# Graph convolution: VectorE in groups of eight tiles, radial products on two halves of TensorE's rows, spilled edges in halves of 61

## The chip, the cores and the metric

One core of one Trainium2 chip runs the whole program. The metric is the device time of one execution in microseconds (us); the median of three executions is given with the lowest and the highest.

## The reference

The inputs are features x of 12,500 nodes (32 numbers each) and 200,000 edges with a source, a destination, a weight and a vector of three. Two blocks are added to x, each on the normalized and rectified x: first twelve message-passing layers, then one equivariant convolution. The change lies in the convolution and in the lists that feed it:

```python
R = jax.nn.relu(abs_distances[:, None] @ w1 + b1) @ w2 + b2
...
Fj = features[src]
...
acc = acc + _NORM[i] * jnp.einsum('euv,ef,evi,ofi->euo', Rb[..., k], Yf, Fb, C)
...
out = out.at[dst].add(msg)
```

Each edge has 64 hidden values of its distance, a radial row made of them by w2 and b2, a product of that row with the features of its source node (8 scalars and 8 vectors of three) and the edge's direction, and the result is added to the destination node. Here the distance is the edge's weight.

## The kernel before, in words

The program first sorts the edges into slots by destination block (100 blocks of 125 nodes) and source: 2,000 tiles of 125 slots. Edges that find no slot are "spilled": they go into lists, one for each destination block, cut in halves of 64 lanes; two halves make a tile. The loop that places list entries (L994 to L1022) runs five turns; VectorE computes rows and POOL stores the records in turn. Then marks are made for the layers, and the twelve layers run. The convolution comes last.

In the convolution a unit is 20 tiles, and two units (a pair, one for each half of the buffers) make one turn of every engine's loop, 50 turns. Ahead of it VectorE mixes w2 and b2 into 448 columns (`w2_mix`, L1232 to L1236): 256 for the scalar products, 192 for the vector ones. The 65th row of `w2_mix` is the bias, and the hidden values have a row of ones against it.

- SP loads the slot records of a unit (`load_rec`, L628) when VectorE has signalled `unit_done` for the buffer half; before the first it waits until VectorE has cleared the buffers (`rec_cleared`).
- POOL then claims the half (L669) and gathers the source nodes' features, one indirect DMA per tile with 125 rows (L741). Spilled tiles take 128 rows (L760).
- ScalarE loads the distances to all 64 hidden rows (`load_far`, L1512, one DMA per unit), computes the hidden layer of a quad, 64x512 (L1518), the marks that say which lane adds into which node (L1534, L1539), and copies the scalar features (L1556).
- TensorE computes the radial rows tile by tile, f32 with 65 rows against 448 columns (`radial_net`, L1845), into four PSUM banks (`radial`), one a tile; `radial_ready` counts pairs of tiles, and a pair's banks are free again when VectorE has counted `radial_used`. Then `add_quad` (L1856) scatters the messages of the quad before with twelve bf16 products of 128 rows.
- VectorE works on a quad, 4 tiles (`quad_step`, L1308): multiply pair 0 (L1299, L1303), project the features of the next quad on the edge frames (three operations, L1272), multiply pair 1, sum the projections (L1282), then reduce the products (L1326, L1332, L1335), two small combinations (L1288, L1293) of the next quad, the coefficients (L1337, L1338), the spreading on the frames (L1339, L1344) and the split of the message in three bf16 parts (L1350, L1351). Operations that need the result of the one ahead wait on a chain semaphore.

The order on TensorE is `radial_net(n + 1)` and then `add_quad(n)`, written out by hand for the ten quads of a pair. Ahead of VectorE's two main loops stand 108 and 54 empty instructions (`engine_nop`).

After the main part come the spilled tiles in three parts of 24. For each, TensorE transposes the distances, ScalarE stores and loads them again in the spread form, and then the quads go as before, with a scatter in two row halves (L1897, rows 0 to 63 for the first half's lanes and 64 to 127 for the second's, three products of each) and an addition by VectorE to each half's block (L1399).

The layer stage is named by the prediction for its products alone: L1728 (products in 32-column groups), L1743 (f32, 128 rows); and the dense step behind it: L1816 and L1832 (f32, 128 rows).

```python
            def radial_net(nth, slot):
                pe.wait_ge(hidden_ready, nth + 1)
                for pair in range(2):
                    pe.wait_ge(radial_used, 2 * nth + pair + 1)
                    for t in (2 * pair, 2 * pair + 1):
                        last = mm(radial[:, t, 0:MIX_S + MIX_V], hidden[:, slot, t * LANES:(t + 1) * LANES], w2_mix[:, :],
                                  start=True, stop=True)
                    last.then_inc(radial_ready, 1)
```

## Time and profile before

| what | value |
|---|---|
| median of 3 executions | 13195.12 us (13193.26 to 13201.28) |
| the profiled execution | 13174.47 us |
| its span in the profile | 13172.8 us |
| mean granted TensorE clock | 0.748 |
| busy over the span | PE 8745.2 us, DVE 9664.0, ACT 3228.8, POOL 4990.4 |

The profile is of one execution; durations are read from it. Times in it count from the start of the span. PE is TensorE's multiplication, PEld its weight loads, DVE is VectorE, ACT ScalarE, POOL GpSimd, SP the engine that issues most DMAs (SPq its queue). The sort and the lists fill about the first 2,900 us, the layers 3,385 to 9,254, the convolution the rest: its main part begins at about 9,306 and the spilled part at about 12,911. A row's bracket says how long the engine had been idle before, and what ended that ("issue" where the profile shows no releaser).

### The profile page before, as it was taken

The page shows a single profiled execution, that of the slowest core. Times are in us where ns is not written, and L with a number is a line of the kernel's source. Part 1 is how long each engine was busy: PE and PEld are TensorE (multiplying, and loading weights), DVE is VectorE, ACT ScalarE, POOL GpSimd, SP SyncE. Part 2 cuts the span into 40 slices and gives each one's busy share as a digit, 9 for nine tenths or more (in the row PEclk, how much of TensorE's full clock was granted, in tenths as well). Part 3 has the DMA queues.
Part 4 walks back from the last instruction along what each step waited for, and adds up shares of the span by engine and source line. Part 5 has one row for each costly group of instructions (what it writes and reads, how often), then busy time and mean ns, then how long its engine had stood idle before and what let it go on. Part 6 is the DMA issues. An engine that isn't in the chain of part 4 may idle for free.

```text
span 13172.8 us, 342919 instructions
## 1 busy us (share of the span) xinstructions
PE 8745.2 (66%) x127966; PEld 5914.9 (45%) x127967; DVE 9664.0 (73%) x22902; ACT 3228.8 (25%) x7830; POOL 4990.4 (38%) x5027
## 2 busy tenths in 40 slices
PE   2444444400567667667667677777799999999995
PEld 1333333300456556556556566566344444444442
DVE  7666666637666666666666666667899999999996
ACT  0000000018221112112111122121333333333332
POOL 3666666610111111111111111111566666666662
PEclk9999999985788778778788788788555555555555
DMA  4000000027545345345345346445111111111111
GB/s 149 21 21 20 21 21 21 21 106 290 181 136 175 116 132 173 114 132 171 120 133 167 117 145 176 129 144 155 33 33 32 31 31 31 31 33 32 31 31 18
DMA packets 589888, 1210.19 MB, mean 92 GB/s; under 512 B 174306, under 2 KB 204223, under 8 KB 578983
## 3 DMA queue, kind: packets, MB, share of 16 engines
q1 hardware_dynamic: 433688, 1057.84, 24.2%
q0 software_dynamic: 146832, 68.64, 5.7%
q10 hardware_dynamic: 8348, 67.94, 2.1%
q8 instruction: 906, 14.84, 0.4%
q14 instruction: 114, 0.93, 0.0%
HBM read 1051.25 MB, written 140.48 MB: 90 GB/s over the span
## 4 chain that ended last, share of the span: by engine, by line
PE 31%; DVE 21%; issue 17%; another core or an unknown queue 5%; DMA 3%; DVEq 1%; ACT 1%; POOL 1%; SPq 0%; POOLq 0%; ACTq 0%
PE psum L1728 9%; PE psum L1760 8%; PE psum L1743 6%; DVE space L1303 4%; PE psum L1845 4%; DVE space L1335 2%; DMA space<-src_rows 2%; DVE space L1272 2%; DVE space L1344 1%; DVE space L1339 1%; PE psum L1805 1%; PE psum L1832 1%; DVE space L1350 1%; DVE space L1299 1%
## 5 line engine op out<-in xcount | busy, mean ns | idle before, releaser
L1845 PE MATMUL psum<-w_mix,space 65*128 65x448 f32 x4144 | 3283.5, 974 | 375.4 <-DVE space L1303 246.5
L669 POOL TENSOR_TENSOR claim_out<-claim_in 128x1 f32<-128x1 f32 x443 | 95.8, 216 | 6732.3 <-DMA table<-space 2714.8
L741 POOL DMA_INDIRECT space<-feature_table,space x2000 | 2412.0, 1206 | 617.9 <-issue 617.9
L1091 DVE TENSOR_TENSOR space<-psum,space 128x320 f32<-128x320 f32 x2400 | 1065.0, 485 | 1671.9 <-PE psum L1743 1647.3
L1845 PEld LDWEIGHTS psum<-w_mix,space 65*128 65x128 f32 x4144 | 1305.4, 330 | 1711.1 <-issue 1426.8
L1486 ACT ACTIVATE space<-psum 128x375 f32<-128x375 f32 x2400 | 950.4, 435 | 3851.3 <-PE psum L1728 3043.0
L1760 PE MATMUL psum<-space 128*128 128x96 bf16 x24000 | 1437.5, 213 | 362.9 <-issue 304.8
L678 POOL DMA_INDIRECT slots<-space x1568 | 1508.0, 962 | 449.7 <-issue 411.2
L1728 PE MATMUL psum<-space 128*32 128x125 fp8e4 x72000 | 1471.8, 230 | 262.4 <-issue 256.2
L1760 PEld LDWEIGHTS psum<-space 128*128 128x128 fp8e4 x24000 | 1180.1, 100 | 582.4 <-issue 470.6
L1728 PEld LDWEIGHTS psum<-space 128*32 128x32 bf16 x72000 | 1159.2, 101 | 569.9 <-issue 564.6
L1743 PE MATMUL psum<-identity,space 128*128 128x128 f32 x6000 | 963.4, 296 | 474.2 <-ACT space L1486 360.9
L1668 PE MATMUL psum<-space 128*128 128x100 bf16 x1568 | 295.0, 278 | 1281.5 <-DVE space L911 1023.1
L1101 DVE TENSOR_TENSOR space<-space 128x320 f32<-128x320 f32 x2400 | 1061.4, 483 | 0.0
L1097 DVE TENSOR_TENSOR space<-space 128x320 f32<-128x320 f32 x2400 | 1058.9, 482 | 0.0
L1518 ACT ACTIVATE space<-space,b_col,w_col 64x512 f32<-64x512 f32 x518 | 420.7, 813 | 2157.2 <-PE psum L1845 1848.5
L724 POOL DMA_INDIRECT space<-table,space x864 | 842.9, 976 | 268.2 <-issue 265.6
L1743 PEld LDWEIGHTS psum<-identity,space 128*128 128x128 f32 x6000 | 699.2, 151 | 525.3 <-ACT space L1486 391.1
L1668 PEld LDWEIGHTS psum<-space 128*128 128x128 bf16 x1568 | 198.5, 134 | 1371.7 <-DVE space L911 1079.6
L1436 ACT ACTIVATE space<-psum 100x400 bf16<-100x400 f32 x392 | 198.1, 505 | 2314.1 <-remote 1549.8
L1299 DVE TENSOR_TENSOR space<-psum,space 128x512 f32<-128x512 f32 x1036 | 707.1, 683 | 55.8 <-PE psum L1845 32.7
L1534 ACT ACTIVATE space<-columns,space 128x128 bf16<-128x128 f32 x2072 | 655.5, 387 | 95.8 <-issue 76.3
(274 smaller groups left out, 11838.6 us busy)
## 6 DMA issues: line engine op xcount, KB each, us to landing
space<-marks SPq DMA_DIRECT2D x2400, 320.0 KB
space<-src_rows SPq DMA_DIRECT2D x102, 640.0 KB, 4.6
marks<-space SPq DMA_DIRECT2D x100, 640.0 KB, 3.2
space<-distances ACTq DMA_DIRECT2D x100, 640.0 KB
space<-block_ids SPq DMA_DIRECT2D x198, 200.0 KB
slots<-space SPq DMA_DIRECT2D x82, 448.0 KB, 9.8
space<-feature_table,space POOLq DMA_INDIRECT x2072
slots<-space POOLq DMA_INDIRECT x1608, 2.1
```

The source lines that it names most:

```text
L678: g.indirect_dma_start(out=slots, out_offset=bass.IndirectOffsetOnAxis(ap=stage_row[:, s, c:c + 1], axis=0), in_=stage[:, s, c, :], in_off ...
L724: g.indirect_dma_start(out=spill_rows[:, t, :], out_offset=None, in_=table, in_offset=bass.IndirectOffsetOnAxis(ap=spill_rec[:, t, 0:1].bi ...
L741: g.indirect_dma_start(out=gathered_rows[0:SLOTS, half, t, :], out_offset=None, in_=feature_table, in_offset=bass.IndirectOffsetOnAxis(ap= ...
L1091: v.tensor_tensor(row[:, half, :], slots_of_unit[:, half, :], slot_w[:, bass.ds(at * UNIT_TILES + k * HALF_TILES, HALF_TILES)].rearrange(" ...
L1097: v.tensor_tensor(left[:, half, :], row[:, half, :], tops[0][:, half, :], ALU.subtract).then_inc(left_split, 1)
L1101: v.tensor_tensor(least[:, half, :], left[:, half, :], tops[1][:, half, :], ALU.subtract).then_inc(least_split, 1)
L1299: v.tensor_tensor(prod_s[:, at, :, :], radial[:, at, 0:MIX_S].rearrange("p t (u j) -> p t u j", j=2 * U), z[:, :, 0:2, :].rearrange("p t ( ...
L1486: a.activation(to[:, s0:s1, :, :], pair_picked[:, bank, 0:(s1 - s0) * PICK_COLS].rearrange("p (k c r) -> p k c r", k=s1 - s0, r=CAP), ACT.Copy
L1728: last = mm(pair_picked[D * g:D * (g + 1), bank, (s - s0) * PICK_COLS:(s - s0 + 1) * PICK_COLS], parts[:, q * SRC_PER_TILE + s, c, :], cel ...
L1743: last = nc.tensor.transpose(slots_of_unit[:, c * LANE_GROUPS:(c + 1) * LANE_GROUPS, :].rearrange("p t d -> p (t d)"), picked[:, q % 2, c, ...
L1760: last = mm(unit_sums[:, t // SUMS_PER_BANK, to:to + PARTS * D], mark_ring[:, q % RING, 1, t * LANES:(t + 1) * LANES], message_halves[:, q ...
L1845: last = mm(radial[:, t, 0:MIX_S + MIX_V], hidden[:, slot, t * LANES:(t + 1) * LANES], w2_mix[:, :], start=True, stop=True)
```

## The change

- VectorE takes groups of eight tiles (`group_step`); a pair of units is five groups, and 250 groups make the main part. The multiplies stay on pairs of tiles, four pairs a group, two operations each, and the PSUM banks stay four. Projected features and messages have three buffers of eight tiles in place of two of four. Unit hand-overs are signalled after groups 2 and 4.
- TensorE computes pairs of tiles: the bias first, by two bf16 products of 3 rows (the bias is split in three bf16 parts), then two f32 products of 64 rows, the odd tile on rows 64 to 127 with a copy of the weights there. The order is the second quad of a group, the first quad of the next, and then the scatter of the group.
- ScalarE computes the hidden layer on 128 rows x 256 in place of 64 x 512; distances are loaded by two DMAs a unit, and scalars are copied once a group.
- Ahead of the convolution VectorE splits the bias in five chained operations, and SP places it and the second copy of the weights by three DMAs, ahead of the first records.
- Spilled halves hold 61 edges: lists are divided by 61 (a chain of operations in place of a shift), gathers take 125 rows, and the rows from 96 on are cleared once.
- The empty instructions ahead of VectorE's loops are gone.

```diff
-    HALF = LANES // 2
+    HALF, HALF_EDGES = LANES // 2, 61
+    GATHERED = HALF + HALF_EDGES
...
+    GROUP = 2 * QUAD
+    GROUP_PAIRS = GROUP // 2
+    PAIR_GROUPS = 2 * UNIT_TILES // GROUP
+    BUFFER_OF = (0, 1, 0, 1, 2)
...
+            sp.wait_ge(bias_split, 5)
+            for lower in (0, HIDDEN):
+                sp.dma_start(bias_bf[lower:lower + PARTS, :], bias_parts).then_inc(weights_spread, 16)
+            sp.dma_start(w2_mix[HIDDEN:2 * HIDDEN, :], w2_mix[0:HIDDEN, :]).then_inc(weights_spread, 16)
             sp.wait_ge(rec_cleared, 4)
...
             list_step = Chain(dve, "list_steps")
-            LIST_STEPS = 2 * 3 + 8
+            LIST_STEPS = 2 * 3 + 18
...
+            dve.wait_ge(list_free, turns + 1)
+            step(v.memset(spill_rows[96:LANES, :, :], 0.0))
...
+            dve.wait_ge(wide_ready, 2)
+            v.tensor_copy(bias_parts[:, 0, :], tops[0]).then_inc(bias_split, 1)
+            dve.wait_ge(bias_split, 1)
+            v.tensor_tensor(bias_words[:, 0, :], bias, bias_parts[:, 0, :], ALU.subtract).then_inc(bias_split, 1)
...
-            def quad_step(kind, i, q8, ahead):
+            def group_step(kind, i, g, ahead):
...
-                multiply(kind, nth, q8, 0)
+                multiply(kind, nth, g, 0)
+                multiply(kind, nth, g, 1)
                 if ahead:
-                    framed_ready = project(kind, i + (q8 + 1) // kind.quads, nxt)
-                multiply(kind, nth, q8, 1)
+                    framed_ready = project(kind, i + (g + 1) // kind.groups, nxt)
+                multiply(kind, nth, g, 2)
                 if ahead:
                     summed = project_sums(kind, nxt, framed_ready)
-                dve.wait_ge(radial_used, 2 * nth + 4)
+                multiply(kind, nth, g, 3)
+                if ahead:
+                    plus = project_plus(kind, nxt, summed)
+                dve.wait_ge(radial_used, GROUP_PAIRS * nth + GROUP_PAIRS + 2)
...
             first_project(Main, 0)
-            for _ in range(108):
-                v.engine_nop()
...
-            def radial_net(nth, slot):
+            def radial_pair(nth, slot, pair):
                 pe.wait_ge(hidden_ready, nth + 1)
+                pe.wait_ge(radial_used, 2 * nth + pair + 1)
+                for odd in range(2):
+                    mm(radial[:, 2 * pair + odd, 0:MIX_S + MIX_V], ones_bf[odd * HIDDEN:odd * HIDDEN + PARTS, :],
+                       bias_bf[odd * HIDDEN:odd * HIDDEN + PARTS, :], start=True, stop=False)
+                for odd in range(2):
+                    last = mm(radial[:, 2 * pair + odd, 0:MIX_S + MIX_V],
+                              hidden[odd * HIDDEN:(odd + 1) * HIDDEN, slot, pair * LANES:(pair + 1) * LANES],
+                              w2_mix[odd * HIDDEN:(odd + 1) * HIDDEN, :], start=False, stop=True)
+                last.then_inc(radial_ready, 1)
...
-                    for q8 in range(PAIR_QUADS):
-                        nth = (j * CHUNK_PAIRS + m) * PAIR_QUADS + q8
-                        net(nth + 1, q8 + 1)
-                        add_quad(nth, q8)
+                    for g in range(PAIR_GROUPS):
+                        nth = (j * CHUNK_PAIRS + m) * PAIR_GROUPS + g
+                        second_quad(nth)
+                        first_quad(nth + 1)
+                        add_group(nth, g)
...
-                a.activation(hidden[0:HIDDEN, slot, :], far, ACT.Relu, bias=b1_col[:, 0:1], scale=w1_col[:, 0:1]
+                a.activation(hidden[:, slot, :], far, ACT.Relu, bias=b1_col[:, 0:1], scale=w1_col[:, 0:1]
```

## Rows read from the trace of the kernel before

**Rows 1.** Windows, steady convolution: us, then busy (count) per engine, PEclk, DMA, GB/s.
```profile
10500.00:11500.00 1000.00, 928.45 (x2786) 413.56 (x2785) 974.51 (x2648) 396.28 (x977) 675.60 (x584) 0.50 0.18 32
```
**Rows 2.** Groups by line, 10000 to 12500 us: busy us, mean ns | idle before, ended by.
```profile
L1845 PE MATMUL psum<-w_mix,space 65*128 65x448 f32 x2783 | 2206.1, 974 | 175.9 <-DVE space L1303 141.4 <-issue 34.0 <-ACT space L1518 0.6
L741 POOL DMA_INDIRECT space<-feature_table,space x1394 | 1681.6, 1206 | 431.1 <-issue 431.1
...
L1299 DVE TENSOR_TENSOR space<-psum,space 128x512 f32<-128x512 f32 x696 | 475.0, 682 | 13.3 <-PE psum L1845 10.0 <-issue 2.9
...
L1303 DVE TENSOR_TENSOR space<-psum,space 128x384 f32<-128x384 f32 x696 | 379.5, 545 | 0.0
```
**Rows 3.** Timeline of one quad: start us, us, engine, line, operation [idle before, releaser].
```profile
10505.20 0.68 DVE L1299 TENSOR_TENSOR space<-psum,space 128x512 f32<-128x512 f32 x1
...
10505.44 0.53 PE L1856 MATMUL psum<-space 128*128 128x32 bf16 x12
...
10505.80 0.55 DVE L1303 TENSOR_TENSOR space<-psum,space 128x384 f32<-128x384 f32 x1
...
10506.26 0.58 DVE L1272 TENSOR_TENSOR space<-space 128x96 f32<-128x96 f32 x3
...
10506.40 6.34 PE L1845 MATMUL psum<-w_mix,space 65*128 65x448 f32 x8 [0.43 <-DVE space L1303]
...
10507.37 0.55 DVE L1303 TENSOR_TENSOR space<-psum,space 128x384 f32<-128x384 f32 x1
...
10507.83 0.44 DVE L1282 TENSOR_REDUCE space<-space 128x96 f32<-128x288 f32 x1
...
10508.19 0.94 DVE L1326 TENSOR_REDUCE space<-space 128x96 f32<-128x768 f32 x1
...
10509.05 0.18 DVE L1288 TENSOR_TENSOR space<-space 128x32 f32<-128x32 f32 x1
...
10511.76 0.29 DVE L1350 TENSOR_TENSOR space<-space 128x128 f32<-128x128 f32 x1
10512.08 0.37 DVE L1351 TENSOR_TENSOR space<-space 128x128 f32<-128x128 f32 x1
...
10512.37 0.68 DVE L1299 TENSOR_TENSOR space<-psum,space 128x512 f32<-128x512 f32 x1
```
**Rows 4.** Timeline around the start of the spilled part: first radial products from a stop.
```profile
12890.82 0.94 POOL L760 DMA_INDIRECT space<-feature_table,space  x1 [0.30 <-issue]
...
12919.72 12.31 PE L1845 MATMUL psum<-w_mix,space 65*128 65x448 f32 x16 [8.87 <-ACT space L1518]
...
12923.10 0.69 DVE L1299 TENSOR_TENSOR space<-psum,space 128x512 f32<-128x512 f32 x1 [10.31 <-PE psum L1845]
...
12926.09 0.69 DVE L1299 TENSOR_TENSOR space<-psum,space 128x512 f32<-128x512 f32 x1 [1.33 <-PE psum L1845]
```
**Rows 5.** Timeline, spilled part: the scatter in two row halves.
```profile
13045.81 0.51 PE L1897 MATMUL psum<-space 64*128 64x32 bf16 x24
```
**Rows 6.** Timeline, layer stage: weight loads where the shape of the products changes.
```profile
6004.15 0.86 PEld L1728 LDWEIGHTS psum<-space 128*32 128x32 bf16 x60 [0.17 <-issue]
```
**Rows 7.** Timeline: a unit's records loaded, and its first gather.
```profile
10526.31 0.26 SPq L628 DMA_DIRECT2D space<-slots  x1
...
10530.12 1.19 POOL L741 DMA_INDIRECT space<-feature_table,space  x1 [0.58 <-issue]
```
**Rows 8.** Timeline: VectorE's first multiply of the convolution.
```profile
9305.79 0.69 DVE L1299 TENSOR_TENSOR space<-psum,space 128x512 f32<-128x512 f32 x1 [5.31 <-issue]
```
**Rows 9.** Timeline, list stage: two chained operations of eight elements.
```profile
2766.40 0.17 DVE L1016 SCALAR_TENSOR_TENSOR space<-space 128x8 f32<-128x8 f32 x1
2766.60 0.17 DVE L1018 TENSOR_SCALAR space<-space 128x8 f32<-128x8 f32 x1
```
**Rows 10.** Timeline, dense step behind the layers: eight f32 products of 128 rows, twice.
```profile
9238.20 1.81 PE L1832 MATMUL psum<-weights,space 128*128 x8
...
9242.07 1.00 PE L1832 MATMUL psum<-weights,space 128*128 x8
```

More of the change, by code:

```diff
@@ L1212, in _ @@
             norm_relu(1).then_inc(wide_ready, 1)
-            step(v.memset(hidden[HIDDEN:HIDDEN + 1, :, :], 1.0))
             v.memset(rec[:, :, :, 0:1], 0.0).then_inc(rec_cleared, 1)
@@ L1261, in frames_of @@
-            def frames_of(kind, q8):
-                return kind.recs(q8)[:, :, FRAME:FRAME + 9].rearrange("p t (f k) -> p t f k", k=3)
-            def project(kind, i, q8):
-                vec = kind.rows(q8)[:, :, U:D].rearrange("p t (v k) -> p t v k", k=3)
-                if kind is Main and q8 % QUADS == 0:
-                    dve.wait_ge(rec_loaded[q8 // QUADS], 16 * i + 16)
-                if kind is Over and q8 == 0:
+                chain, groups, first_group, first_turn = conv_step, PAIR_GROUPS, 0, 0
@@ new lines, in _, with frames_of, project @@
+                row_of, rec_of = row_tiles, rec_tiles
+            class Over:
+                chain, groups, first_group, first_turn = over_step, SPILL_GROUPS, MAIN_GROUPS, UNIT_PAIRS
+                row_of, rec_of = spill_rows, spill_rec
+            def frames_of(kind, g):
+                return kind.rec_of[:, g * GROUP:(g + 1) * GROUP, FRAME:FRAME + 9].rearrange("p t (f k) -> p t f k", k=3)
+            def project(kind, i, g):
+                vec = kind.row_of[:, g * GROUP:(g + 1) * GROUP, U:D].rearrange("p t (v k) -> p t v k", k=3)
+                if kind is Main and g in (0, 2):
+                    dve.wait_ge(rec_loaded[g // 2], 16 * i + 16)
+                if kind is Over and g == 0:
@@ L1328, in quad_step @@
                 if ahead:
[L1329 removed]
+                    minus = project_minus(kind, nxt, plus)
                 if kind is Main:
@@ L1332, in quad_step @@
                 scalars = chain.mark(v.tensor_reduce(row[:, :, 0:U], prod_s[:, :, 0:U, :], AX, ALU.add))
-                if ahead:
-                    minus = project_minus(kind, nxt, plus)
                 v.tensor_reduce(coefs[:, :, :, 0], prod_s[:, :, U:2 * U, :], AX, ALU.add)
@@ L1524, in main_small, with mark_lanes @@
                 if q == 0:
-                    act.wait_ge(far_loaded[half], 16 * i + 16)
-                small_layer(nth, q8 % 2, far_rows[:, half, q * QUAD * LANES:(q + 1) * QUAD * LANES],
+                    act.wait_ge(far_loaded[half], 32 * i + 32)
+                small_layer(nth, q8 % 2, far_rows[:, half, q * QUAD // 2 * LANES:(q + 1) * QUAD // 2 * LANES],
                             isinstance(nth, int) and nth < 2)
-            def mark_lanes(nth, q8, recs, first):
+            def mark_lanes(nth, q8, recs, first, groups):
                 gap, at = (q8 % 2) * QUAD, (q8 % MARK_RING) * QUAD
@@ L1836, in _ @@
                 pe.wait_ge(biased, layer * OUTS + OUTS)
-            pe.wait_ge(wide_ready, 2)
-            def radial_net(nth, slot):
+            pe.wait_ge(weights_spread, 16 * 3)
+            def radial_pair(nth, slot, pair):
                 pe.wait_ge(hidden_ready, nth + 1)
-                for pair in range(2):
-                    pe.wait_ge(radial_used, 2 * nth + pair + 1)
-                    for t in (2 * pair, 2 * pair + 1):
-                        last = mm(radial[:, t, 0:MIX_S + MIX_V], hidden[:, slot, t * LANES:(t + 1) * LANES], w2_mix[:, :],
-                                  start=True, stop=True)
-                    last.then_inc(radial_ready, 1)
@@ L1851, in add_quad, with first_quad, second_quad, add_group @@
+                last.then_inc(radial_ready, 1)
+            def first_quad(group):
+                for pair in range(2):
+                    radial_pair(2 * group, 0, pair)
+            def second_quad(group):
+                for pair in range(2):
+                    radial_pair(2 * group + 1, 1, pair)
+            def add_group(nth, g):
+                pe.wait_ge(lanes_marked, 2 * nth + 2)
                 pe.wait_ge(messages_ready, nth + 1)
-                for t in range(QUAD):
-                    tile = (q8 % QUADS) * QUAD + t
+                for t in range(GROUP):
+                    tile = (g * GROUP + t) % UNIT_TILES
+                    ring = ((2 * g + t // QUAD) % MARK_RING) * QUAD + t % QUAD
@@ L1854, in add_quad @@
                     to = (tile % SUM_BLOCKS) * D
                     for c in range(PARTS):
-                        last = mm(conv_sums[:, tile // SUM_BLOCKS, to:to + D], lane_marks[:, (q8 % MARK_RING) * QUAD + t, :],
-                                  edge_halves[:, (q8 % 2) * QUAD + t, c, :, 1], start=False, stop=True,
+                        last = mm(conv_sums[:, tile // SUM_BLOCKS, to:to + D], lane_marks[:, ring, :],
+                                  edge_halves[:, BUFFER_OF[g] * GROUP + t, c, :, 1], start=False, stop=True,
```

353 lines of the change are left out of this document (195 added, 158 removed).

## The prediction

> **What bounds the kernel now.** I read the windows of the trace first, then the lines of the convolution, then its timeline, quad by quad. In a steady millisecond of the convolution [rows 1] VectorE is busy 974.5 us of 1,000 and TensorE 928.5: two engines nearly full, at a granted TensorE clock of 0.50 (the 1.2 GHz level). The groups by line [rows 2] tell which of them sets the pace: in 2,500 us the first multiply (L1299) stood waiting 10.0 us on TensorE, while the radial product (L1845) stood 141.4 us on VectorE's L1303. So VectorE sets the time and TensorE follows close behind. The timeline of one quad [rows 3] gives the period: L1299 starts at 10505.20 and again at 10512.37, 7.17 us. Over the 2,500 us there are 696 of these multiplies, two a quad [rows 2]: 7.18 us a quad with the loop's longer ones, 71.8 for the ten of a pair of units, **14.36 us for eight tiles now**. POOL's gathers (1,206 ns each, 1.495 us apart) fill 60 of those 71.8 us [rows 2], and POOL waits for a load the rest.
>
> TensorE fills four PSUM banks a quad. It starts at 10506.40, 0.05 us after the second multiply (ending at 10506.35) gives two banks back, and eight passes of .745 us run 6.34 us [rows 3]. Per tile that is two passes, because f32 is done in two.
>
> **VectorE with eight tiles at once.** The elements are the same. Of a quad's 19 operations the four multiplies stay on pairs of tiles; the other 15 are issued once for eight tiles where they were issued twice. What an operation costs beyond its elements: from L1303 (384 elements, next start .46 us later) to L1326 (768, .86 later) is 1.04 ns an element, which leaves .06 us fixed [rows 3]. 15 x .06 = .90 us. An operation that waits for the one ahead of it pays about .13 more: L1350 (128 elements) to L1351 takes .32 where 128 elements cost .19 [rows 3]; four such waits go, .52 us. Sum 1.42, and the loop's back edge still comes once per pair. **A group of eight would take about 12.9 us if nothing waited**, 1.46 less than two quads; x 250 groups = 365 us. That is the most that the change can give by VectorE alone.
>
> **TensorE's part.** The four banks hold two pairs of tiles, a group needs four, so pairs 2 and 3 can only be computed after multiplies 0 and 1 of the same group have been read. This is new: before, a quad's whole rest lay between. A multiply of a pair takes 1.06 us (10505.20 to 10506.26) and the projection of eight tiles, three operations of 192 elements, .81. So multiply 2 would come 2 x 1.06 + .81 = 2.93 us into the group, multiply 3 1.72 later (1.06 and one reduction of 576 elements, .66). TensorE can start at about 1.24: the second multiply ends at 1.15, and the scatter of the group before (24 products, twice the 12 of .48 to .53 us [rows 3]) ends at about 1.24. With P the time from there to pair 2 and Q that from one pair to the next, VectorE waits P - 1.69 and then Q - 1.72, in all P + Q - 3.41 a group. **The change pays only while that is under 1.46, P + Q under 4.87.**
>
> P from a cold start [rows 4]: TensorE starts at 12919.72, VectorE's multiply at 12923.10: 3.38 us for two tiles of two passes, 4 x .745 plus .40 of first weight load and tail; the second pair follows 2.99 later. Now the bias is two bf16 products of three rows, and the two tiles lie on rows 0 to 63 and 64 to 127.
> - Do the halves run side by side? The one place in the trace with such pairs is the spilled scatter: 24 products of 64 rows took .51 us [rows 5], as long as 12 of 128 rows [rows 3]. They do there, in bf16. So a pair of tiles is two pass times, 1.49, not four. Bound above: no overlap, four passes.
> - The bias: one pass of 448 columns, half of an f32 tile's .745 x 2 cycles, .37 side by side. Two in a row is the upper bound.
> - The products now change between 3, 64 and 128 rows. Where the layers go from 128-row f32 weights to products in 32-column groups, the weight loader idles .17 us [rows 6], of which some .09 is not hidden, at full clock. I take .09 per change; the bounds are 0 (only the row count changes, not the columns) and .18 (the same at half clock).
>
> P = .40 + .37 + 1.49 + .09 = 2.35; Q = .37 + 1.49 + .16 of weight load + 2 x .09 = 2.20. P + Q = 4.55, waits 1.14, **a group 14.04 us: .32 less than now, -80 us over 250**.
>
> The Trainium skill, in "TensorE: Matmul & The Clock Gate" (Part 3, packing small matmuls), says that matmuls start and end in program order. The rows above speak against it here: with strict order (three products on one half, then three on the other) the 24 would take 16 slots, and they take 12. By that rule the two f32 passes of one half would hold back the other half, and the time would be that of the rival "in order" below.
>
> "TensorEngine Tiling (Array Packing)" in the Trainium skill says under Key Properties that a change of the tiling mode drains the engine, which speaks against bias products of three rows ahead of products of 64. The row of .17 agrees that there is a price; by the rule with nothing hidden, the sum is that of the rival "dear changes".
>
> **The rest.** POOL: a unit's rows were handed over at 10526.31 and its first gather came at 10530.12 [rows 7], 3.8 us; eight gathers x 1.495 less one and 2.35 of landing make 16.6 us to the first group's rows, wanted at T + 3.0 = 17.0 for a group of T = 14. Cover .4 us; without it, the price is what is lacking, once per pair of units (50). The far loads now write 128 partitions in pieces of 512 B; ScalarE, whose layer is now 128x256 in place of 64x512, is busy 396 of 1,000 us [rows 1] and hides both.
>
> Start of the convolution: VectorE stood 5.31 us in 108 nops [rows 8] that go. Against that, the load of the first records now stands in SP's queue behind three more DMAs and the wait for the bias split (five chained operations, some +5), eight gathers come before the first projection instead of four (+6), and group 1's rows come 12 us after group 0's while VectorE asks 3 us after (+9 before it falls into step). Net +13, from 0 to +25. The second nops (54) give 2.7 back.
>
> List of spilled edges: ten chained operations more in each of five turns, .20 us each [rows 9], on the path since the list is built by VectorE and POOL in turn: +10, and +2 once; the clearing of the spill rows, 2304 elements x 1.04 ns, +2.4. Halves of 61 instead of 64 give four halves more, still one turn. The spilled part: nine groups at 1.4 less, about -13, its gathers of 125 rows at 1.21 instead of .94 us [rows 2, 4] and the longer first wait give some back: -10, from -20 to +15. Sum of the rest: 10 + 2 + 2.4 + 13 - 2.7 - 10 = **+15**.
>
> 13,174.5 (the profiled execution) - 80 + 15 = 13,109.5. The median of the runs, 13,195.1, stands 20.6 above that execution; the forecast is for the median: **13,130 us**.
>
> **Rivals.**
> 1. Cheap changes: no price for a change of rows. P = 2.10, Q = 1.87, waits .56, group 13.46: -225, POOL's cover gone (+10): about 12,995. For: the products keep all 128 columns. Against: [rows 6].
> 2. Dear changes, .18 each: P = 2.44, Q = 2.38, group 14.31: -12, with the rest 13,198: no change.
> 3. Full clock: TensorE's clock rises since it works less. The layers' f32 products of 128 rows rose from 1.81 to 1.00 us per eight in that stage [rows 10]. Passes halve, no wait is left, group 12.9, POOL short .7 per pair: -365 + 35 + 15: about 12,880. Against: [rows 1], 0.50 with the engine full; in rows times passes its work stays the same.
> 4. Slower, **the halves don't overlap in f32**: P = .40 + 2 x .37 + 4 x .745 = 4.1, Q = 3.7; waits 4.4, group 17.3, +740: about 13,950. It decides from P + Q = 4.87 on. For: no f32 product of 64 rows is in the trace, and f32 streams at half rate. Against: [rows 5].
> 5. Slower, in order: half 1 starts with half 0's last pass. One pass more per pair: P = 3.1, Q = 2.95, group 15.5, +295: about 13,505.
> 6. Gathers late: groups wait for rows each pair, +2 us x 50 on the likeliest: about 13,230. A second turn of spilled edges would be worse and needs over 144 halves.
>
> **How the numbers follow.** Likeliest case .28, cheap changes .22, dear .12, full clock .08, no overlap .13, in order .08, late gathers .06, anything else .03. Under 0.2% (26 us) a measurement can't tell this kernel from no change. Faster: .28 + .22 + .08 less .05 for the likeliest with a price over .14: .53. Same: dear and a part of the likeliest, .15. Slower .32. Range 12,870 (full clock) to 13,520 (in order); outside are no overlap and part of the rest, under 2 in 10. The likeliest alone spans 12,995 to 13,198 by the bounds of the change's price.
>
> **What would show it.** Right: the multiply of pair 2 waits .6 us on TensorE and that of pair 3 .5, group period near 14.0 and back-to-back pairs 2.2 apart at clock 0.50; VectorE busy under 93%. Wrong: pair starts 3 or 3.7 apart (order, no overlap), a clock of 1.0, waits of VectorE on gathers, or a period near 12.9. If the period is right and the time is not, look at the start of the convolution and the list.

## The result, and the profile after

| | before | after |
|---|---|---|
| median of 8 executions, same chip | 13199.56 us (13193.26 to 13223.72) | 12898.7 us (12889.29 to 12944.88) |
| profiled execution, its span | 13174.47, 13172.8 us | 12902.74, 12901.1 us |

The ratio is 0.9774 (95% interval 0.9761 to 0.9786): 301 us less, where 65 had been forecast. The two profiled executions differ by 272; the table cuts their traces into stages by the starts of VectorE's operations: the first layer's split of the features (3377.81 before, L1181), the clearing of the records ahead of the convolution (L1260 after), the first multiply of the convolution (L1347), the 1000th.

| stage, us | before | after | difference | forecast |
|---|---|---|---|---|
| sort, lists, marks | 3377.8 | 3400.9 | +23 | +14 |
| the twelve layers | 5905.5 | 5681.6 | **-224** | **0** |
| clearing to the first multiply | 22.4 | 30.3 | +8 | +10 (with group 1) |
| main part, to multiply 1000 | 3598.4 | 3515.2 | -83 | -80 |
| spilled part | 268.6 | 273.2 | +5 | -10 |

The convolution did what was forecast. The larger part of the gain came in a stage to which the forecast gave no term.

**The convolution.** Windows of after, as [rows 1]:

```profile
10500.00:11500.00 1000.00, 673.85 (x3414) 216.78 (x3412) 909.45 (x1635) 368.61 (x917) 699.85 (x597) 0.58 0.19 32
```

Lines of after, 10000 to 12500 us, as [rows 2]:

```profile
L772 POOL DMA_INDIRECT space<-feature_table,space x1420 | 1728.4, 1217 | 424.8 <-issue 420.9 <-DMA space<-slots 4.0
...
L1347 DVE TENSOR_TENSOR space<-psum,space 128x512 f32<-128x512 f32 x711 | 487.9, 686 | 168.9 <-PE psum L1901 131.8 <-issue 35.6
...
L1320 DVE TENSOR_TENSOR space<-space 128x192 f32<-128x192 f32 x534 | 158.6, 350 | 20.0 <-DMA space<-feature_table,space 20.0
```

Timeline of after, as [rows 3]: the last group of a pair of units, in which VectorE projects the features of the next pair's first group (L1320), and then the start of that group:

```profile
10510.64 0.68 DVE L1347 TENSOR_TENSOR space<-psum,space 128x512 f32<-128x512 f32 x1
...
10510.87 0.81 PE L1922 MATMUL psum<-space 128*128 128x32 bf16 x24 [3.87 <-DVE space L1401]
...
10511.85 0.55 PE L1898 MATMUL psum<-space,ones_bf 3*128 3x448 bf16 x2 [0.17 <-DVE space L1351]
...
10512.33 1.86 PE L1901 MATMUL psum<-w_mix,space 64*128 64x448 f32 x4
10513.31 0.95 DVE L1320 TENSOR_TENSOR space<-space 128x192 f32<-128x192 f32 x3 [0.46 <-DMA space<-feature_table,space]
...
10514.12 0.55 PE L1898 MATMUL psum<-space,ones_bf 3*128 3x448 bf16 x2
10514.24 0.69 DVE L1347 TENSOR_TENSOR space<-psum,space 128x512 f32<-128x512 f32 x1
...
10516.40 0.10 PEld L1898 LDWEIGHTS psum<-space,ones_bf 3*128 3x128 bf16 x2 [1.29 <-DVE space L1351]
...
10516.52 0.69 DVE L1347 TENSOR_TENSOR space<-psum,space 128x512 f32<-128x512 f32 x1 [0.47 <-PE psum L1901]
...
10528.13 0.55 PE L1898 MATMUL psum<-space,ones_bf 3*128 3x448 bf16 x2 [0.56 <-DVE space L1351]
...
10530.53 0.69 DVE L1347 TENSOR_TENSOR space<-psum,space 128x512 f32<-128x512 f32 x1 [0.59 <-PE psum L1901]
```

VectorE is no longer full (909 of 1,000 us, 974.5 in [rows 1]). From TensorE's start at 10511.85 to the multiply of pair 2 at 10514.24 it takes 2.39 us (P, forecast 2.35), and from there to that of pair 3 2.28 (Q, forecast 2.20). In this group VectorE itself comes late to pair 2, since its rows do; in the next one P is 2.40 (10528.13, 10530.53), and the multiply stands .59 us on TensorE. The four f32 passes of a pair of tiles run 1.86 us; eight with 65 rows, each alone in the array, took 6.34 [rows 3], so four 3.17.

**The layers.** First the kernel before, timeline around one batch of eight gathers of spilled rows (POOL, L724):

```profile
4983.75 0.96 POOL L724 DMA_INDIRECT space<-table,space  x1 [0.34 <-issue]
...
4985.02 1.06 POOL L724 DMA_INDIRECT space<-table,space  x1 [0.30 <-issue]
4985.03 0.28 PE L1728 MATMUL psum<-space 128*32 128x125 fp8e4 x4 [0.46 <-issue]
...
4986.53 0.27 PE L1728 MATMUL psum<-space 128*32 128x125 fp8e4 x4 [0.47 <-issue]
...
4987.27 0.27 PE L1728 MATMUL psum<-space 128*32 128x125 fp8e4 x4 [0.47 <-issue]
...
4992.63 0.94 POOL L724 DMA_INDIRECT space<-table,space  x1 [0.30 <-issue]
...
4995.29 0.39 ACT L1486 ACTIVATE space<-psum 128x250 f32<-128x250 f32 x1 [5.29 <-remote]
...
4997.32 0.89 DVE L1091 TENSOR_TENSOR space<-psum,space 128x320 f32<-128x320 f32 x2 [10.85 <-PE psum L1743]
```

While the gathers start 1.25 us apart, TensorE's products come in fours with some .47 us of idle "issue" between, and VectorE stands 10.85 us. The same stage in the kernel after:

```profile
4940.41 1.21 POOL L755 DMA_INDIRECT space<-table,space  x1 [0.18 <-issue]
...
4943.72 1.02 PE L1782 MATMUL psum<-space 128*32 128x125 fp8e4 x48
4943.97 1.20 POOL L755 DMA_INDIRECT space<-table,space  x1 [0.30 <-issue]
4944.05 0.89 DVE L1137 TENSOR_TENSOR space<-psum,space 128x320 f32<-128x320 f32 x2 [1.47 <-PE psum L1797]
...
4950.67 0.27 PE L1782 MATMUL psum<-space 128*32 128x125 fp8e4 x3 [0.44 <-issue]
...
4950.92 0.89 DVE L1137 TENSOR_TENSOR space<-psum,space 128x320 f32<-128x320 f32 x2 [4.38 <-remote]
```

The gathers now take 125 rows and 1.2 us each, mostly start 1.5 us apart, and 48 products run in one piece beside them. The stall is weaker, not gone: later in the batch products still come in threes. The waits between 4000 and 8600 us, before and then after, say the same: in total, times, longest.

```profile
DVE space L1091 <- PE psum L1743: 1313.9, 450, 13.7
```

```profile
DVE space L1137 <- PE psum L1797: 1056.9, 443, 6.8
```

### The profile page after: what moved, and what is told of

It is laid out like the page before. It is cut to its first block, busy times and chain, and to the rows that moved or that the text cites. A ratio compares the mean times of both kernels' runs of the same rounds, so it can differ in the third digit from the quotient of the medians.

```text
span 12901.1 us, 340699 instructions
## 1 busy us (share of the span) xinstructions
PE 7829.1 (61%) x130038; PEld 5214.8 (40%) x130039; DVE 9371.2 (73%) x19079; ACT 3103.5 (24%) x7571; POOL 5268.9 (41%) x5027
## 4 chain that ended last, share of the span: by engine, by line
PE 37%; DVE 16%; issue 15%; POOL 3%; DMA 3%; another core or an unknown queue 2%; ACT 1%; DVEq 1%; SPq 0%; POOLq 0%; ACTq 0%
PE psum L1782 10%; PE psum L1814 9%; PE psum L1901 6%; PE psum L1797 6%; POOL space L772 2%; DVE space L1383 2%; PE psum L1898 2%; DVE space L1351 2%; DMA space<-src_rows 2%; DVE space L1382 2%; PE psum L1886 1%; PE psum L1859 1%; DVE space L1387 1%; DVE space L1394 1%
## 5 line engine op out<-in xcount | busy, mean ns | idle before, releaser
L1901 PE MATMUL psum<-w_mix,space 64*128 64x448 f32 x4144 | 1820.7, 975 | 0.0
L1782 PE MATMUL psum<-space 128*32 128x125 fp8e4 x72000 | 1544.1, 231 | 306.8 <-issue 294.3
L1814 PE MATMUL psum<-space 128*128 128x96 bf16 x24000 | 1388.0, 212 | 222.9 <-issue 155.2
L755 POOL DMA_INDIRECT space<-table,space x864 | 1062.2, 1229 | 278.2 <-issue 278.2
L1347 DVE TENSOR_TENSOR space<-psum,space 128x512 f32<-128x512 f32 x1036 | 710.9, 686 | 263.4 <-PE psum L1901 212.9
L1922 PE MATMUL psum<-space 128*128 128x32 bf16 x6000 | 200.4, 188 | 1087.9 <-DVE space L1401 963.3
L1722 PEld LDWEIGHTS psum<-space 128*128 128x128 bf16 x1568 | 198.1, 134 | 1374.7 <-DVE space L942 1082.6
L1922 PEld LDWEIGHTS psum<-space 128*128 128x128 bf16 x6000 | 180.9, 104 | 1366.9 <-issue 1356.1
```

The lines of the kernel that those rows point to most:

```text
L755: g.indirect_dma_start(out=spill_rows[0:GATHERED, t, :], out_offset=None, in_=table, in_offset=bass.IndirectOffsetOnAxis(ap=spill_rec[0:GA ...
L1347: v.tensor_tensor(prod_s[:, at, :, :], radial[:, bank, 0:MIX_S].rearrange("p t (u j) -> p t u j", j=2 * U), z[:, :, 0:2, :].rearrange("p t ...
L1782: last = mm(pair_picked[D * g:D * (g + 1), bank, (s - s0) * PICK_COLS:(s - s0 + 1) * PICK_COLS], parts[:, q * SRC_PER_TILE + s, c, :], cel ...
L1814: last = mm(unit_sums[:, t // SUMS_PER_BANK, to:to + PARTS * D], mark_ring[:, q % RING, 1, t * LANES:(t + 1) * LANES], message_halves[:, q ...
L1901: last = mm(radial[:, 2 * pair + odd, 0:MIX_S + MIX_V], hidden[odd * HIDDEN:(odd + 1) * HIDDEN, slot, pair * LANES:(pair + 1) * LANES], w2 ...
```

## The experiments

A kernel that ran once has one time. The chips differ by up to 0.7% in the kernel before, whose median on the same chip stands with each. "Layers" and "main" are the stages of the table above; the gap is the median from the start of one layer gather to the next of its batch.

### Is it the layers' gather?

```diff
a128 (on after)
-  out=spill_rows[0:GATHERED, t, :] ... ap=spill_rec[0:GATHERED, t, 0:1]
+  out=spill_rows[0:LANES, t, :] ... ap=spill_rec[0:LANES, t, 0:1]
b125 (on before)
-  out=spill_rows[:, t, :] ... ap=spill_rec[:, t, 0:1]
+  out=spill_rows[0:125, t, :] ... ap=spill_rec[0:125, t, 0:1]
```

> The changed kernel, but the gathers of the spilled edges in the layers (L755) take 128 rows again, as before; halves of 61, the convolution and all else as changed. What is to be explained: the layers' stage (first split of the features to the table of the convolution) took 5904 us before and 5682 us after, 223 us less, though only these gathers changed there. Theory G (the gathers' form does it): layers back to about 5900 us, whole time about 12,899 + 220 = 13,120; TensorE again stands in fours of products during the gathers. Rival L (something else than the gathers: the place of the buffers, the lists' order, the clock): layers stay near 5680 us, whole time near 12,900.

> The kernel before, but the layers' gathers of spilled edges take 125 rows in place of 128 (and the rows from 96 on are cleared once); the edges in lanes 125 to 127 of a spilled tile are left out of the layers. Nothing of the convolution is changed. Theory G: layers 5904 - 222 = about 5680 us, whole time about 13,199 - 220 = 12,980. Rival L: no change, 13,200.

On one chip, where before took 13277.99: a128 took 13226.51, ratio 0.9968 (0.9957 to 0.9978), layers 5993. b125 took 13026.24, ratio 0.9816 (0.98 to 0.9833), layers 5784; the layers are read from its profiled execution, at 13095.99 the longest of five. Three rows fewer in the layers' gather alone make some 250 us in either kernel (13277.99 less 13026.24 in the one, 0.9968 against 0.9774 in the other); without them the rest of the change is worth 0.3%.

### Rows, packets or pace?

Three things change with the 125 rows: the number of rows, how the DMA records cut them (128 rows: 16 packets of 1,024 B; 125 rows: 5 of 3,200 and 11 of 100), and the pace, since POOL takes longer over them.

```diff
a126, a127 (on after)
-  spill_rows[0:GATHERED, ...
+  spill_rows[0:LANES - 2, ...        (a127: LANES - 1)
a128paced, a128paced2 (on a128), b_paced (on before), behind each gather of the layers
+  for _ in range(6):                 (a128paced2, b_paced: 26)
+      g.engine_nop()
a_unit128 (on a128), ahead of each gather of a batch but the first
+  pool.wait_ge(unit_added, units + RING + t)
```

> The changed kernel with 126 rows in the layers' gathers. In the DMA records a gather of 128 rows is 16 data packets of 1024 B, one of 8 rows for each DMA engine, and a gather of 125 rows is 5 data packets of 3200 B (25 rows) and 11 of 100 B. Theory P (the number of data packets counts, as each keeps an engine from serving others): 126 is 14 packets of 9 rows, so nearly as dear as 128: layers 5850 to 5900 us, whole time 13,070 to 13,120. Rival S (any form that is not 128 is good, or fewer rows are): layers about 5680, whole time 12,900.

> The changed kernel with 128 rows in the layers' gathers and six empty instructions on POOL behind each, so that gathers start further apart than the 1.26 us of before, nearer to the 1.5 us of 125 rows. Rival R (the pace does it: 125-row gathers take POOL 1.23 us where 128-row ones take 0.98): most of the gain comes back, layers 5680 to 5750. Theory P (packets): the layers stay at 5880 us or more, as every gather costs the same and the batch only lasts longer.

> The changed kernel with 127 rows in the layers' gathers. Theory P (data packets): 125 rows go as 5 packets of 25 rows, 126 cost nearly as much as 128 (layers 5978 against 5993 us on one chip, where 125 rows in the kernel before gave 5784); 127 has no divisor up to 16, so one data packet of 127 rows is left: layers as short as with 125 rows or shorter, by 0 to 100 us, unless POOL takes much longer to write such a gather. Rival N (the fewer rows, the better; or a number other than 125 is bad): layers near those of 126, some 200 us longer than with 125.

> 128 rows in the layers' gathers with 26 empty instructions on POOL behind each; six had moved the starts from 1.25 to 1.31 us apart, so these should give about 1.5, the pace of 125 rows. Rival R (pace): layers some 200 us shorter than with 128 rows unpaced. Theory P: no shorter, and rather 20 to 60 us longer, since a batch lasts longer (six empty instructions: 6037 against 5993 us).

> The changed kernel with 128 rows in the layers' gathers, each held until TensorE has finished one more unit, so that they start some 2.9 us apart all through a layer instead of in batches of eight. Measured so far, starts within a batch and layers: 128 rows 1.25 us 5993, 126 rows 1.30 us 5978, 128 rows 1.73 us 5419, 127 rows 2.9 us 5297. Theory R (how close the gathers follow one another decides, not their form): layers 5230 to 5320 us though these are 128-row gathers. Rival P (the packets of 127 rows are the better form, the pace is not all): layers at 5400 or more. After the last runs theory P has nothing for it but that pair.

> The kernel before with 26 empty POOL instructions behind each gather of the layers and nothing else changed (its gathers keep 128 rows; they start some 1.73 us apart in place of 1.25). Theory R: the layers fall by as much as they did in the kernel after with the same edit (there 5,993 at 1.25 us and 5,419 at 1.73), so to about 5,400 from 5,906, and the whole to about 12,680, below the kernel after, without any part of the change. Rival: the gain hangs on something else that the change moved (the spill lists of 61, the order of the stage), and then the layers stay at 5,780 or more, as with 125 rows at 1.51 us.

| kernel | rows | gap, us | layers, us | time, us | before on that chip |
|---|---|---|---|---|---|
| before | 128 | 1.25 | 5906 | 13199.56 | |
| a128 | 128 | 1.25 | 5993 | 13226.51 | 13277.99 |
| a126 | 126 | 1.30 | 5978 | 13204.22 | 13277.99 |
| a128paced | 128 | 1.31 | 6037 | 13266.94 | 13277.99 |
| b125 | 125 | 1.51 | 5784 | 13026.24 | 13277.99 |
| after | 125 | 1.51 | 5682 | 12898.7 | 13199.56 |
| a128paced2 | 128 | 1.73 | 5419 | 12630.61 | 13240.2 |
| b_paced | 128 | 1.74 | 5463 | 12728.3 | 13295.3 |
| a127 | 127 | 2.90 | 5297 | 12526.52 | 13240.2 |
| a_unit128 | 128 | 3.46 | 5318 | 12558.84 | 13250.38 |

The row count falls first: 126 rows are as slow as 128. The packets seemed to hold after that run, since 126 rows come in 14 even ones. a127 does not part packets from pace: by the DMA records its data come in 4 packets a gather (three of 4,096 B, one of 3,968), not in the one that was expected and fewer than with 125 rows, but its gathers are also the dearest of all for POOL and 2.90 us apart. Its layers are the shortest:

```profile
L755 POOL DMA_INDIRECT space<-table,space x758 | 1984.2, 2618 | 694.8 <-issue 643.4 <-PE psum L1814 51.3
```

a128paced did not reach a pace of its own (1.31 us) and told nothing. What ends the packets are 128 rows in their 16 packets at other paces: a128paced2, 1.73 us apart, gives the layers back at 5419, and a_unit128, 3.46 apart, at 5318. **The pace decides.** Kernels with the same gap scatter: the eight here with 125 rows and 1.51 us have layers of 5657 (a_early) to 5793 us (a_conv128p). Beyond that scatter the time falls as the gap grows. b_paced closes it: 26 empty POOL instructions in the kernel before, and nothing of the change, are worth 567 us, more than the whole change. In its waits over the same window VectorE stands 933.4 us on TensorE, 5.6 at most, where before had 1313.9 and 13.7:

```profile
DVE space L1093 <- PE psum L1745: 933.4, 512, 5.6
```

TensorE's clock has a part in this. In before the five f32 products of L1743 take .73 us at 4980.28, where the granted clock is 1.00 (2.4 GHz), and 1.33 at 4995.73, behind the batch in which TensorE's products came in fours; there it is .50 (1.2 GHz). Over 4000 to 8600 us it is .81 in before and .87 in b_paced:

```profile
4000.00:8600.00 4600.00, 3247.17 (x85205) 2735.11 (x85203) 2979.37 (x6316) 895.01 (x2034) 704.08 (x786) 0.81 0.48 143
```

```profile
4000.00:8600.00 4600.00, 3479.60 (x92629) 2932.59 (x92639) 3236.78 (x6861) 981.43 (x2210) 777.75 (x849) 0.87 0.52 155
```

How much of the gain is the clock and how much the stops themselves was not parted. In after it is .82, so there the clock gives little.

### The same in the convolution

```diff
a_conv128 (on after)
-  out=gathered_rows[0:SLOTS, half, t, :] ... ap=rec[0:SLOTS, half, t, 0:1]
+  out=gathered_rows[:, half, t, :] ... ap=rec[:, half, t, 0:1]
a_conv128p (on a_conv128), behind each of these gathers
+  for _ in range(16):
+      g.engine_nop()
```

> The changed kernel with 128 rows in the gathers of the convolution (L772), so that they too start 1.25 us apart; the layers' gathers stay at 125 rows. In the layers TensorE gets its products in fours while gathers run 1.25 us apart, and there it loads instructions all the time (700 packets of 16 KB in 4,600 us); in the convolution's loop it loads none (2 packets in 2,500 us). Theory I (close gathers starve the supply of instructions): the convolution's products are not stretched, main part 3515 or up to 30 less as rows come earlier; only the last, unrolled pair of units may get slower. Rival M (close gathers disturb TensorE's operands or results anywhere): f32 products no longer .745 apart, main part 3,650 or more.

> The kernel after with the convolution's gathers in 128 rows, as in the run that took 14,174 us, but with 16 empty POOL instructions behind each gather, so that they start some 1.5 us apart in place of 1.25. Theory R (pace: gathers too close together hold up TensorE's signals, whatever their rows): VectorE's long waits on radial_ready go, and the first to the 1000th multiply takes 3,515 to 3,560 us (after 3,515), the whole about 12,910 to 12,960. Rival F (form: a gather of 128 rows, in packets of 1,024 B, does it at any pace): the long waits stay once per pair and the stage takes over 4,300 us, the whole over 13,700.

a_conv128 took 14173.95 (before 13234.08), main part 4803: neither theory as put. Its timeline, with the gathers 1.25 us apart:

```profile
10528.34 0.94 POOL L772 DMA_INDIRECT space<-feature_table,space  x1 [0.30 <-issue]
...
10528.44 1.86 PE L1901 MATMUL psum<-w_mix,space 64*128 64x448 f32 x4
10529.59 0.95 POOL L772 DMA_INDIRECT space<-feature_table,space  x1 [0.31 <-issue]
...
10537.10 0.95 POOL L772 DMA_INDIRECT space<-feature_table,space  x1 [0.30 <-issue]
10541.54 0.69 DVE L1347 TENSOR_TENSOR space<-psum,space 128x512 f32<-128x512 f32 x1 [14.06 <-remote]
10541.62 0.60 ACT L1567 ACTIVATE space<-space,b_col,w_col 128x256 f32<-128x256 f32 x1 [14.91 <-remote]
```

The products are as fast as ever (1.86 us a pair) and end at 10530.30. VectorE and ScalarE need nothing but their count of `radial_ready`, and resume only at 10541.5, 4.4 us after the last gather began. The trace's semaphore events put the counts for the products that ended at 10528.02 and 10530.30 at 10541.52 and 10541.60; in after, 919 of 922 recorded counts come 0.02 to 0.03 us behind an end. So by the record the products run on in time and their signal comes late. The ends of products are modelled in the profile, so a late writing of the results would look the same. Here it took a run of gathers: they follow 1.25 us apart from 10513.29 on, and the counts at 10516.36, 10517.61 and 10518.94 still came at once. The waits of a_conv128 between 10000 and 12500 us:

```profile
ACT space L1567 <- remote: 856.3, 52, 19.9
DVE space L1347 <- remote: 732.2, 52, 14.5
```

a_conv128p has the same 128 rows 1.52 us apart. Main part 3532, in 13016.22 us (before 13295.3); neither wait is among its long ones, and the multiply waits for TensorE's products again, little more than in after (131.8 us above):

```profile
DVE space L1349 <- PE psum L1903: 162.8, 263, 1.6
```

The form does not do it; the pace does, here too.

### The terms of the convolution

```diff
a_onehalf: both tiles of a pair on rows 0 to 63
-  hidden[odd * HIDDEN:(odd + 1) * HIDDEN, ...], w2_mix[odd * HIDDEN:(odd + 1) * HIDDEN, :]
+  hidden[0:HIDDEN, ...], w2_mix[0:HIDDEN, :]
a_nobias: no bias
-  for odd in range(2):
-      mm(radial[:, 2 * pair + odd, ...], ones_bf[...], bias_bf[...], start=True, stop=False)
a_bias64: 64 rows, zero but for three
-  ones_bf[odd * HIDDEN:odd * HIDDEN + PARTS, :], bias_bf[odd * HIDDEN:odd * HIDDEN + PARTS, :]
+  ones_bf[odd * HIDDEN:(odd + 1) * HIDDEN, :], bias_bf[odd * HIDDEN:(odd + 1) * HIDDEN, :]
a_early: half of a reduction ahead of multiply 2, both combinations ahead of multiply 3
+  chain.mark(v.tensor_reduce(sum_v[:, 0:QUAD, ...], prod_v[:, 0:QUAD, ...], AX, ALU.add))
   multiply(kind, nth, g, 2)
...
-  multiply(kind, nth, g, 3)
   if ahead:
       plus = project_plus(kind, nxt, summed)
+      minus = project_minus(kind, nxt, plus)
+  multiply(kind, nth, g, 3)
```

> The changed kernel with both tiles of a pair computed on rows 0 to 63 (the odd tiles take the even tiles' hidden values), so that no two f32 products can run side by side; the bias products stay. Theory (the halves carry the change): P 2.39 + 1.49 = 3.88, Q 2.28 + 1.49 = 3.77, waits 4.24 in place of 1.06, group 17.2, main part 3515 + 795 = about 4,310 us, so slower than before by over 500. Rival: the halves bring little and VectorE's groups carry it; main part below 3,600.

> The changed kernel without the two bias products of each pair; the bias b2 is left out of the radial rows. The group of eight tiles takes 14.00 us in the changed kernel, P is 2.39 and Q 2.28 (first pair after a start, and from pair to pair). By the prediction's sum the bias costs .37 and the changes of rows .09 each: P 1.93, Q 1.73, waits .24 + .01 in place of 1.06, group 13.2, main part 3515 - 200 = about 3,315 us (some 20 more if the gathers' rows come late). Rival: TensorE's waits are not what a group's 14.0 consists of beyond 12.9, so main part 3,500.

> The changed kernel with the bias products on 64 rows each (the rows beyond the third are zeros), so that bias and radial products of a pair have the same number of rows; the two changes per pair between 3 and 64 rows are gone. Prediction's theory (a price of about .09 per change, which the rows of after allow: .48 from bias start to the first product where .37 is the bias itself): P 2.30, Q 2.10, group 13.73, main part 3515 - 65 = 3,450 us. Rival (the .1 is the pipeline's own and not the change of rows): main part 3,515.

> The changed kernel with VectorE's order changed: the reduction of the vector products of the first four tiles (L1376) comes between the projection and multiply 2, and the sums of the next group's projections (L1336, L1341) come ahead of multiply 3. Work that does not depend on pairs 2 and 3 fills the two waits of .59 and .47 us; one operation more. Theory (a group is 12.9 us of VectorE and 1.06 of waits): group 13.0 to 13.2, main part 3515 - 200 to 240 = about 3,295 us, some 30 more if the rows of a pair's first group come late (they take 16.6 us from hand-over, wanted at T + 3). Rival: POOL or the scatter sets the pace behind the waits, main part 3,450 or more.

a_onehalf: 13699.0 us (before 13240.2), main part 4254 (4,310 expected). Four passes on the same rows:

```profile
10501.37 0.55 PE L1898 MATMUL psum<-space,ones_bf 3*128 3x448 bf16 x2
10501.47 0.69 DVE L1347 TENSOR_TENSOR space<-psum,space 128x512 f32<-128x512 f32 x1 [2.07 <-PE psum L1901]
10501.85 3.35 PE L1901 MATMUL psum<-w_mix,space 64*128 64x448 f32 x4
```

3.35 us against 1.86: the halves do run side by side in f32, and without that the groups of eight would lose. The prediction had drawn from the Trainium skill, "TensorE: Matmul & The Clock Gate", Part 3 (packing small matmuls), where matmuls start and end in program order, that one half might hold back the other. These two rows deny that inference for f32 as the scatter did for bf16.

a_nobias: 12694.88 (before 13240.2), main part 3323, where 3,315 was expected: .77 us a group less than after. It is made up otherwise than expected: the median group inside a pair takes 12.9 to 13.0 us (13.2 expected), the last of a pair 14.4, since rows come late there, and the clock in the steady millisecond rose to .68.

a_bias64: 12749.8 (before 13250.38), main part 3366, 149 us less than after where 65 had been expected. Its rows beside those of after:

```profile
10511.89 0.55 PE L1899 MATMUL psum<-space,ones_bf 64*128 64x448 bf16 x2 [0.18 <-DVE space L1352]
10512.24 1.70 PE L1902 MATMUL psum<-w_mix,space 64*128 64x448 f32 x4
...
10513.73 0.58 PE L1899 MATMUL psum<-space,ones_bf 64*128 64x448 bf16 x2
10513.99 0.69 DVE L1348 TENSOR_TENSOR space<-psum,space 128x512 f32<-128x512 f32 x1 [0.29 <-PE psum L1902]
```

From the bias to the f32 products .35 us in place of .48, from these to the next bias 1.49 in place of 1.79: P is 2.10 and the pairs follow 1.84 apart (10511.89, 10513.73), here at a clock of .50 as in after. So the two changes of row count of a pair cost .43 together, some .2 each. The Trainium skill, "TensorEngine Tiling (Array Packing)", Key Properties, says that a change of the tiling mode drains the engine; these rows agree that there is a price. The clock adds to it: .74 in the steady millisecond and .96 in a stretch of one group, where after had .50 all through the group shown.

```profile
10500.00:11500.00 1000.00, 505.79 (x3566) 234.94 (x3564) 945.87 (x1710) 383.72 (x963) 732.40 (x623) 0.74 0.20 33
10516.90:10520.60 3.70, 1.48 (x10) 0.47 (x6) 3.70 (x6) 2.01 (x5) 3.09 (x3) 0.96 0.13 14
```

How much of the 149 us is the clock and how much the rows was not parted.

a_early: 12743.35 (before 13250.38), main part 3380 where 3,295 was expected. Groups inside a pair take some 13.14 us, as expected; the last of a pair takes 14.7, since VectorE projects the next pair's first rows there, and they come late:

```profile
10507.37 0.90 DVE L1320 TENSOR_TENSOR space<-space 128x192 f32<-128x192 f32 x3 [1.05 <-DMA space<-feature_table,space]
```

### Versions

best1 is a_unit128 and a_early together; best2 adds a_bias64 and the 128-row gathers of a_conv128; best3 is best2 without these gathers.

> Both together: one 128-row gather per unit in the layers and VectorE's order changed. If the two don't touch each other: layers 5230 to 5320, main part 3,295, whole time 12,899 - 380 - 220 = about 12,300 us against 13,200 of the kernel before.

> One 128-row gather per unit in the layers, VectorE's changed order, bias products on 64 rows, and 128-row gathers in the convolution. With VectorE's order changed the first group of a pair waits for its rows (14.6 us in place of 13.15); eight gathers 1.25 us apart bring them 2 us earlier. Theory: every group 12.9 to 13.15, main part 3,230 to 3,290, layers 5290, whole time about 12,375 - 100 = 12,275 us on the chip of the last runs, ratio to before about 0.927. Rival: the rows are not what the first group waits for, main part 3,360 as with VectorE's order alone.

> The kernel after with three edits together: one 128-row gather of the layers per unit, the earlier reductions on VectorE, and bias products of 64 rows (the convolution's gathers stay at 125 rows). Alone they gave layers 5,318, main part 3,380 and main part 3,366 (after 5,682 and 3,515); the first two together 5,290 and 3,372, in 12,401 us. Theory A (they add, since the third shortens P and Q and the second what VectorE still waits for): a group near VectorE's own 12.9 us, main part 3,250 to 3,300, the whole about 12,310. Rival L (the rows of a pair's first group come late already, by one wait of 1 us in 70): the main part cannot fall much below 3,370, and the whole stays at 12,380 to 12,400.

best1: 12400.67 us (12376.56 to 12412.87) against 13250.38, ratio 0.936 (0.9344 to 0.9377); layers 5290, main part 3372 (12,300 in all and 3,295 expected, short by the late rows of a_early). best2: 13741.40 against 13234.08, ratio 1.0388 (1.036 to 1.0416), main part 4720, where 12,275 and under 3,290 had been expected; one of its four executions took 26953.99, and why was not found. Its convolution gathers 1.25 us apart, and pays for it as a_conv128 does. best3: 12430.83 against 13295.3, ratio 0.935 (0.9334 to 0.9366), main part 3398: no further gain, so its expectation A falls. VectorE is the bound again, and the shorter products buy nothing; the last group of a pair still waits for rows (median 14.5 us, 13.2 inside a pair), as its rival L had it. best3 between 10000 and 11000 us:

```profile
10000.00:11000.00 1000.00, 506.29 (x3544) 226.15 (x3544) 954.98 (x1769) 385.32 (x956) 713.92 (x616) 0.73 0.20 33
```

## Why the prediction was wrong in its size

- **The layers: the step that failed.** Under "The rest" the 125-row gathers were priced only in the spilled part of the convolution ("its gathers of 125 rows at 1.21 instead of .94 us"). The diff makes the same edit in the layers' gather, 864 of them, and the prediction had no term for it, as if a longer instruction on an idle engine could cost nothing and bring nothing. It brought 224 us: 108 batches, 2.1 us each. b125 and a128 show the place, a128paced2, a_unit128 and b_paced the reason, the pace. The trace of before showed the stall (products in fours, VectorE 10.85 us idle behind a batch); the forecast had not read that stage for it.
- **The group: as forecast, in sum.** P 2.39 for 2.35, Q 2.28 for 2.20, the median group 14.00 for 14.04, main part -83 for -80. VectorE's own work is 12.8 us a group (909 of 1,000 us at 14.06), forecast 12.9. The waits on TensorE in a group whose rows come in time are .59 and .47, where .6 and .5 stood.
- **The price of a change of rows: too low, and made good by luck.** It is some .2 us each, a little above the .18 that was the upper bound, where .09 was taken. Other terms were too high: the .16 us of weight load in Q isn't there (without the changes a pair takes .35 + 1.49), and of P's .40 of first load and tail some .24 is left (2.10 less .37 and 1.49, a_bias64). With the changes taken away P is 2.10 as in the rival "cheap changes", and the main part 149 us shorter where that rival stood 145 below the likeliest; but part of the 149 is the clock. Of "dear changes" the price came true, and not the sum.
- **The clock: .58 in the steady millisecond and not .50**, so a little of the rival "full clock". That the time measured, 12,898.7, lies close to that rival's 12,880 is chance: its group of 12.9 us isn't there, and the layers make the difference.
- **POOL's cover: not .4 us but lacking**, .46 in the group shown, at the rows of the next pair's first group, 20.0 us in 2,500 (L1320). It costs next to nothing there, since TensorE's products for pair 2 end only at 10514.19 (10512.33 + 1.86), until a_early moves VectorE ahead.
- **The small terms.** The start: +8 to the first multiply, and the first group took 20 us for 14, together what the +13 said. Lists and clearing came out +23 for +14, but that stage takes 3370 (b_paced) to 3425 us (b125) with the old lists, so the difference tells nothing. The spilled part came out +5 for -10 and was not followed further.
- **The rivals.** No overlap and in order fall by 1.86 against 3.35 us. Late gathers show as waits of .46 us, not as 2.

## What to carry to other kernels

A change of the shape of a DMA can change its pace (128 rows 1.25 us apart, 125 rows 1.51), and the pace belongs in the sum wherever that line runs, also in stages that the change is not about. Gathers issued as fast as POOL can were the dearest way here: one per unit of other work gave the layers 590 us less than bursts at 1.25 us (5906 to 5318, two chips), and 26 empty instructions behind each gather some 440 (5906 to 5463, two chips). When an engine waits for a signal whose work the trace shows as done, look at what else issues at that moment.

## What was not expected of the hardware

- With indirect gathers 1.25 to 1.31 us apart, TensorE's signals were recorded up to 13.5 us after the end of the product (10528.02, 10541.52), and in the layers its products came in fours. At 1.5 us in the convolution next to nothing of it is left (main part 3532 in a_conv128p, 3515 in after), in the layers a part. What the gathers and TensorE's signals share was not found; which gap is enough was tried only at those of the table.
- POOL's time for a gather does not follow its rows: 962 to 1,000 ns for 128 rows, 1,022 for 126, 1,201 to 1,239 for 125, and 2,618 for 127 (means of a run's gathers).
- Two f32 products of 64 rows on different halves take the time of one: 1.86 us for four passes, 3.35 on the same half.
